# Turning the input of a chunk with two transposes of two columns each, and writing it to DRAM as two repeated halves

## Chip, core and metric

The kernel runs on one core of one Trainium2 chip. The metric is the device time of one execution in microseconds (us). TensorE is called PE below, VectorE DVE, ScalarE ACT, GpSimd POOL and SyncE SP, as in the profile; SP issues all of the DMAs here except for the table gather, which POOL issues.

## What is computed

The program is the forward pass of a recommender model with three parts that are added up: a linear part, a small dense network (three layers) and a cross network ("CIN") of three layers. The part that matters here is the cross network.

```python
x_embeds = emb_W[fld, discrete_x]                       # (1024, 26, 16)
x0 = concatenate([x_embeds, dense_x[:, :, None] * dense_proj], axis=1)   # (1024, 39, 16)
xj = x0
p_list = []
for W in (cin_W0, cin_W1, cin_W2):
    cin_out = einsum('bcd,bnd,fcn->bfd', xj, x0, W)
    p_list.append(cin_out.sum(axis=-1))                 # summed over d
    xj = cin_out
cin_logits = concatenate(p_list, axis=1) @ cin_out_W + cin_out_b
return linear_logits + dnn_logits + cin_logits
```

Each column d of the 16 is treated like each other one, and the result is a sum over d. So the order in which the columns d stand inside a tile does not matter for the result.

## The kernel before

**Tiles and chunks.** The 1024 rows are cut into 8 tiles of 128. Each tile has 16 columns d, and a chunk is one group of DG = 4 of them, so 4 x 128 = 512 (CW) columns: NC = 32 chunks, numbered n, four to a tile. The x of a chunk is a matrix of 39 fields by 512 columns. The cross network of a chunk is made as products of pairs of fields: DVE multiplies an operand R (fields shifted) by an operand S, giving Qb; ACT rounds it to the high part QHb; DVE subtracts to get the low part QLb; PE then multiplies the high and low parts with weights (lines 466 to 477, and 483 to 485 for a shorter group). DVE works one chunk ahead of PE.

**How x gets there.** The path that the change touches runs over four engines for each chunk n from 1 to 31:

- ACT, `spread_x` (line 620): copies the embeddings E of a tile into EX, laid out as d, then fields. The fields stand there twice, so 78 (XR) values for each d, with two copies for each call. A call takes 4, 8 or 12 columns d.
- PE, `x_transpose` (line 432): four transposes, one for each d, each of 78 columns of EX; they fill 78 x 512 of the PSUM bank psX.
- ACT, `empty_xt` (line 635): copies psX into X, 78 x 512 in SBUF.
- SP, `factors` (line 337): writes X to the DRAM tensor XD with one DMA (78 rows of 2 KB), waits until it has landed (`x_out`, line 345), and then reads the operands S, R, TRS and TQ back from XD with its rows repeated and shifted. The second copy of the fields in XD lets a shifted read run past field 38 without a wrap.

**Order.** All of SP's DMAs are issued in one program order, chunk by chunk. The R operands are single-buffered over the chunks: the read for chunk n waits for DVE's product of chunk n - 1 (line 352). So SP goes round one loop for each chunk: the write of X, the wait for it, two reads of S and a small third one, R, TRS, TQ, R and R. On PE and ACT the work besides the products (transposes, the dense network's layers, the copies) is put by hand into slots between the groups of products (`slots`, line 70, and the tables SPREAD and REST). The DMAs of chunk n + 1 thus lie beside PE's work on chunk n or earlier.

Of the kernel before, what the change touches and what calls it, by code (L numbers as in the profile page):

```python
# [5 lines left out]
P = 128  # L6
# [4 lines left out]
N = NS + ND  # L11
D = 16
# [4 lines left out]
DG = 4  # L17
NG = D // DG
CW = DG * P
# [15 lines left out]
PW = 2 * P  # L35
BIGS = 3
NE = N + TOP + 1
XR = 2 * N
# [69 lines left out]
def build(nc, table, discrete_x, dense_x, params, W1, W2, W3, w0, w1c, w2c, consts, out):  # L108
# [7 lines left out]
    with ExitStack() as ctx:  # L116
        def sb(name, shape, dt=fp32):
            return ctx.enter_context(nc.sbuf_tensor(name, shape, dt))

        def pb(name):  # L120
            return ctx.enter_context(nc.psum_tensor(name, [P, 512], fp32))

        def sem(name):
            return ctx.enter_context(nc.semaphore(name))

        ident = sb("ident", [P, P])
# [9 lines left out]
        idx = sb("idx", [P, NT, NS], i32)  # L136
        dns = sb("dns", [P, NT, ND])
        E = [sb(f"E{p}", [P, EW, SW]) for p in range(2)]
        EX = sb("EX", [P, D, XR])
        ED = sb("ED", [P, K0 * P])  # L140

        AH = sb("AH", [KM, KT + 1, P], fr)
# [12 lines left out]
        A0H = sb("A0H", [P, K0, PW], fr)  # L155
        A0L = sb("A0L", [P, K0 - 1, PW], fr)

        X = [sb(f"X{p}", [XR, CW]) for p in range(2)]
        S = [sb(f"S{p}", [KM, 2, CW]) for p in range(2)]
        TRS = sb("TRS", [P, 2, CW])  # L160

# [17 lines left out]
        half = sb("half", [P, PW])  # L179
# [18 lines left out]
        psX = pb("psX")  # L198
# [12 lines left out]
        x_out = sem("x_out")  # L211
# [38 lines left out]
        ex_done = sem("ex_done")  # L250
# [3 lines left out]
        xt_free = sem("xt_free")  # L254
# [31 lines left out]
        def shared(n):  # L286
            return n - SWITCH + 1 if n >= SWITCH else 0
# [4 lines left out]
        def view(tile, width, offset, *dims):  # L292
            return bass.AP(tile, offset, [[width, P], *dims])

        def rows_from(x, first, step):
            return bass.AP(x, first * CW, [[CW, N], [step * CW, RPT], [1, CW]])
# [21 lines left out]
        @block.sync  # L318
        def _(sp):
            sp.dma_start(idx[:, :, :], discrete_x.rearrange("(p t) f -> p t f", t=NT)).then_inc(idx_in, 16)  # L320
            sp.dma_start(prm[:, :], params[:, :]).then_inc(prm_in, 16)
            for j in (0, 2, 1):
                sp.dma_start(w2raw[:, VPART[j], :], w2c[:, VPART[j], :]).then_inc(w2_in[j], 16)
            for j in range(3):
                m = slice(j * ND, (j + 1) * ND)
                sp.dma_start(w1raw[:, m, :], w1c[:, m, :]).then_inc(w1_in[j], 16)
            sp.dma_start(ident[:, :], consts[:, :]).then_inc(id_in, 16)
            sp.dma_start(dns[:, :, :], dense_x.rearrange("(p t) f -> p t f", t=NT)).then_inc(dns_in, 16)
            sp.dma_start(w0a[:, :, :], w0[:, 0, :, :]).then_inc(w0_in, 16)
            sp.dma_start(w0b[:, :, :], w0[:, 1, :, :]).then_inc(w0_in, 16)  # L330
            sp.dma_start(d1raw[:, :, :].rearrange("p k (h c) -> p (k h) c", c=CW),
                         W1.rearrange("q p c -> p q c")).then_inc(d_in[0], 16)
            sp.dma_start(d2raw[:, :, :], W2.rearrange("q p c -> p q c")).then_inc(d_in[1], 16)
            sp.dma_start(d3raw[:, :, :].rearrange("p (q k) c -> p q (k c)", k=2),
                         W3.rearrange("q p c -> p q c")).then_inc(d_in[2], 16)

            def factors(n):
                x, s = XD[n % 2], S[n % 2]
                sp.wait_ge(xt_free, n)
                if n >= 3:  # L340
                    sp.wait_ge(mul_done, 4 * n - 4)
                if n - 2 >= SWITCH:
                    sp.wait_ge(tb_in, 32 * shared(n - 2))
                sp.dma_start(x[:, :], X[n % 2][:, :]).then_inc(x_out, 16)
                sp.wait_ge(x_out, 16 * n)
                for v in range(2):
                    sp.dma_start(s[0:KR, v, :], rows_from(x, RPT * v, 0)).then_inc(s_in[n % 2], 16)
                if n >= SWITCH:
                    sp.dma_start(s[KR:KM, :, :], bass.AP(x, 2 * XE * CW, [[2 * CW, XE], [CW, 2], [1, CW]])).then_inc(s_in[n % 2], 16)
                for g in (0, "s", 1, 2):  # L350
                    if n >= 2:
                        sp.wait_ge(mul_done, 4 * n - 4 + POS[g] + 1)
                    if g == "s" and n >= SWITCH:
                        if n == SWITCH:
                            sp.wait_ge(bt_ps, 3)
                        for first in (1, 1 + TS, 1 + 2 * TS):
                            sp.dma_start(TRS[first:first + LP + 1, :, :],
                                         bass.AP(x, 2 * XE * CW, [[2 * CW, LP + 1], [TOP * CW, 2], [1, CW]])
                                         ).then_inc(r_in[NB], 16)
                        sp.wait_ge(ql_done, 4 * (n - 1) + POS["s"] + 1)  # L360
                        for first, count in ((0, XR), (XR, N)):
                            sp.dma_start(TQ[first:first + count, 1, :], x[0:count, :]).then_inc(tb_in, 16)
                    elif g == "s":
                        for j in range(2):
                            sp.dma_start(TRS[j:KR:RPT, 0, :], x[TOP + j:TOP + j + N, :]).then_inc(r_in[NB], 16)
                    else:
                        sp.dma_start(R[0:KR, g, :], rows_from(x, RPT + 2 * RPT * g, 1)).then_inc(r_in[g], 16)
                        if n >= SWITCH:
                            sp.dma_start(R[KR:KM, g, :], x[g:g + 2 * XE:2, :]).then_inc(r_in[g], 16)

            sp.wait_ge(set_done, 4)
            for n in range(1, NC):
                factors(n)
            sp.wait_ge(fin_sb, 1)
            sp.dma_start(out.rearrange("(p t) o -> p (t o)", t=NT), res[:, :]).then_inc(out_st, 16)
            sp.wait_ge(out_st, 16)
# [18 lines left out]
        def _(pe):  # L395
# [4 lines left out]
            for m in range(VP):  # L400
                last = mm(psX[:, m:m + 1], w2raw[:, 2 * VD + m, :], prm[:, CO + 2:CO + 3], start=True, stop=True)
# [4 lines left out]
            for n in range(N):  # L406
# [3 lines left out]
                last = mm(tbank[n // TB][:, j:j + VW], w1raw[:, n, :], Vx[:, :], start=True, stop=True)  # L410
# [21 lines left out]
            def x_transpose(n):  # L432
                g = n % NG
                if n < NG:
                    pe.wait_ge(ex_done, min(g, 2))
                else:
                    pe.wait_ge(ex_done, 2 * (n // NG) + min(g, 1) + 1)
                if n > 1:
                    pe.wait_ge(xt_free, n - 1)
                for d in range(DG):  # L440
                    last = nc.tensor.transpose(psX[0:XR, d * P:(d + 1) * P], EX[:, g * DG + d, :], ident[:, :])  # L441
                last.then_inc(xt_full, 1)

            def dnn_transpose(t):
# [68 lines left out]
            pe.wait_ge(ef_dve, 2)  # L513
            direct(S1, psD)
            x_transpose(1)
            pe.wait_ge(a_lo, 3)
            pe.wait_ge(bt_hi, 2)
# [14 lines left out]
            low_products(0, 1)  # L532

            run = {"xt": x_transpose, "dn": dnn_transpose, "out": outputs, "bt": turned_tail}

            def logits(t):
# [36 lines left out]
        def _(act):  # L573
            copy = nc.scalar.copy
# [45 lines left out]
            def spread_x(t, d0, nd):  # L620
                p = t % 2
                act.wait_ge(emb_in[p], 16 * NS * (t // 2 + 1))
                act.wait_ge(dense_done, t + 1)
                d = slice(d0, d0 + nd)
                for half in (slice(0, N), slice(N, XR)):
                    last = copy(EX[:, d, half], E[p][:, 0:N, d].rearrange("b n d -> b d n"))
                last.then_inc(ex_done, 1)

            def spread_dnn(t):
                p = t % 2  # L630
# [4 lines left out]
            def empty_xt(n):  # L635
                act.wait_ge(xt_full, n)
                if n >= 3:
                    act.wait_ge(x_out, 16 * n - 32)
                copy(X[n % 2][:, :], psX[0:XR, :]).then_inc(xt_free, 1)

            def empty_dnn(t):
                act.wait_ge(dn_full, t + 1)
# [92 lines left out]
        def _(dve):  # L735
# [18 lines left out]
            def linear_sum(t):  # L754
                p = t % 2
                dve.wait_ge(emb_in[p], 16 * NS * (t // 2 + 1))
                dve.wait_ge(dense_done, t + 1)
                nc.vector.tensor_reduce(lsum[:, t:t + 1], view(E[p], EW * SW, D, [SW, N]), AX.X,
                                        ALU.add).then_inc(lin_done, 1)
# [7 lines left out]
            tt(shift[:, :], shift[:, :], prm[:, AT[6]:AT[9]], ALU.add).then_inc(aff, 1)  # L767
            nc.vector.tensor_reduce(bias[:, :], prm[:, SC:PJ], AX.X, ALU.add).then_inc(aff, 1)
            dve.wait_ge(row_ps, 1)
            for j in range(2):  # L770
# [5 lines left out]
                dve.wait_ge(v_mul, j + 1)  # L776
                nc.vector.tensor_reduce(Vx[:, m], w2raw[:, m, :], AX.X, ALU.add).then_inc(v_sum, 1)
            dve.wait_ge(dns_in, 16)
# [315 lines left out]
```

## Time and profile before

| | us |
|---|---|
| median of 3 runs | 471.8 |
| lowest and highest of the runs | 471.32, 472.5 |
| the profiled execution's own time | 471.85 |
| its span, from the first to the last instruction | 470.0 |
| PE busy in the span | 445.1 |
| DVE busy | 385.5 |
| ACT busy | 248.0 |
| mean granted TensorE clock, share of full speed | 0.993 |

A row of the profile gives the engine, the line of the program and the tiles that it writes and reads (out<-in), then how often it ran, its busy time and the mean of one. PEld is the weight load that belongs to each matmul; it overlaps with PE. What stands behind an arrow is what ended the idle time before. SPq is SP's queue of DMA issues: a row's time there is the issue, not the transfer. A busy PE is not a PE at its peak, since the ends of matmuls are modelled; the distance from one start to the next is the better measure of what a matmul costs.

### The profile page before, as it was taken

How to read it: one execution, taken by the hardware profiler on the slowest of the kernel's cores; microseconds unless marked ns; L12 is line 12 of the kernel's file. 1: busy time of each engine (PE TensorE's matmuls, PEld its weight loads, DVE VectorE, ACT ScalarE, POOL GpSimd, SP SyncE). 2: the span in 40 equal slices, each digit the busy share in tenths (PEclk: the TensorE clock that was granted, in tenths of full speed). 3: DMA queues.
4: the chain of work that ended last, by engine and by line, in shares of the span. 5: the costliest groups of instructions: out<-in, count | busy, mean ns of one | idle time of the engine just before them, and what ended most of it. 6: DMA issues, size and time to landing. Idle time of an engine off the chain costs nothing.

```text
span 470.0 us, 6740 instructions
## 1 busy us (share of the span) xinstructions
PE 445.1 (95%) x2429; PEld 385.6 (82%) x2429; DVE 385.5 (82%) x441; ACT 248.0 (53%) x360; POOL 246.9 (53%) x213
## 2 busy tenths in 40 slices
PE   2998999889999999799999999999999999999996
PEld 2996876778888888688888887888888878888985
DVE  5458989998887988978898999798879999678772
ACT  1246666646564474547645574647535575455440
POOL 5777878878787877777707782587500000000000
PEclk9999999999999999899999999999999999999998
DMA  8972642354646666666556555565555455433400
GB/s 307 389 286 36 180 121 77 98 160 120 170 129 163 166 167 168 168 171 163 141 160 172 139 150 167 163 168 143 156 164 158 154 162 164 137 120 116 135 1 0
DMA packets 44103, 71.77 MB, mean 153 GB/s; under 512 B 8884, under 2 KB 12596, under 8 KB 44069
## 3 DMA queue, kind: packets, MB, share of 16 engines
q1 hardware_dynamic: 37413, 69.51, 46.6%
q0 software_dynamic: 6656, 1.82, 5.8%
q8 instruction: 19, 0.31, 0.3%
q14 instruction: 15, 0.12, 0.1%
HBM read 66.34 MB, written 4.96 MB: 152 GB/s over the span
## 4 chain that ended last, share of the span: by engine, by line
PE 64%; DVE 9%; DMA 8%; ACT 8%; issue 5%; SPq 5%; DVEq 0%; ACTq 0%
PE psA L466 6%; PE psA L467 6%; PE psB L471 6%; PE psB L468 6%; PE psB L477 6%; PE psA L476 6%; PE psO L502 6%; PE psO L505 5%; PE psO L504 5%; DVE Qb L872 5%; DMA XD<-X 3%; DMA R<-XD 2%; ACT QHb L653 2%; PE psA L410 2%; PE psX L441 2%
## 5 line engine op out<-in xcount | busy, mean ns | idle before, releaser
L388 POOL DMA_INDIRECT E<-in_table,idx x208 | 246.6, 1186 | 89.1 <-issue 62.4
L653 ACT CAST QHb<-Qb 127x1024 fp32r<-127x1024 f32 (+1 forms) x95 | 99.9, 1051 | 174.5 <-DVE Qb L872 173.2
L882 DVE TENSOR_TENSOR QLb<-Qb,QHb 127x1024 fp32r<-127x1024 f32 (+1 forms) x95 | 116.1, 1231 | 15.7 <-ACT QHb L653 15.3
L872 DVE TENSOR_TENSOR Qb<-R,S 127x1024 f32<-127x1024 f32 (+1 forms) x93 | 113.6, 1221 | 17.4 <-PE psB L477 14.4
L466 PE MATMUL psA<-QHb,AH 127*128 127x512 f32 (+1 forms) x192 | 77.0, 401 | 4.5 <-ACT QHb L653 3.6
L476 PE MATMUL psA<-QLb,AH 127*128 127x512 f32 (+1 forms) x192 | 75.4, 393 | 0.1
L467 PE MATMUL psA<-QHb,AL 127*128 127x512 f32 (+1 forms) x192 | 75.5, 393 | 0.0
L471 PE MATMUL psB<-QHb,BL 127*128 127x512 f32 (+1 forms) x192 | 75.1, 391 | 0.0
L468 PE MATMUL psB<-QHb,BH 127*128 127x512 f32 (+1 forms) x192 | 75.1, 391 | 0.0
L477 PE MATMUL psB<-QLb,BH 127*128 127x512 f32 (+1 forms) x192 | 75.0, 390 | 0.0
L466 PEld LDWEIGHTS psA<-QHb,AH 127*128 127x128 f32 (+1 forms) x192 | 36.4, 190 | 13.6 <-ACT QHb L653 3.7
L468 PEld LDWEIGHTS psB<-QHb,BH 127*128 127x128 f32 (+1 forms) x192 | 36.3, 189 | 8.0
L471 PEld LDWEIGHTS psB<-QHb,BL 127*128 127x128 f32 (+1 forms) x192 | 36.2, 188 | 8.0
L467 PEld LDWEIGHTS psA<-QHb,AL 127*128 127x128 f32 (+1 forms) x192 | 36.5, 190 | 6.7
L476 PEld LDWEIGHTS psA<-QLb,AH 127*128 127x128 f32 (+1 forms) x192 | 36.2, 188 | 6.9 <-DVE QLb L942 0.3
L477 PEld LDWEIGHTS psB<-QLb,BH 127*128 127x128 f32 (+1 forms) x192 | 36.2, 188 | 6.1
L502 PE MATMUL psO<-A0H,W1H 128*128 128x256 f32 x128 | 37.0, 291 | 4.0 <-ACT A L659 2.4
L502 PE MATMUL psO<-A1H,W2H 128*128 128x256 f32 x128 | 36.3, 284 | 0.0
L504 PE MATMUL psO<-A1L,W2H 128*128 128x256 f32 x128 | 36.2, 283 | 0.0
L505 PE MATMUL psO<-A1H,W2L 128*128 128x256 f32 x128 | 36.2, 283 | 0.0
L879 DVE TENSOR_TENSOR TH<-TQ,TH 39x1024 fp32r<-39x1024 f32 x26 | 31.8, 1223 | 4.9 <-ACT TH L650 4.3
L505 PE MATMUL psO<-A0H,W1L 128*128 128x256 f32 x128 | 35.1, 285 | 0.0
(164 smaller groups left out, 704.1 us busy)
## 6 DMA issues: line engine op xcount, KB each, us to landing
R<-XD SPq DMA_DIRECT2D x93, 234.0 KB
S<-XD SPq DMA_DIRECT2D x62, 234.0 KB
TRS<-XD SPq DMA_DIRECT2D x78, 80.0 KB
XD<-X SPq DMA_DIRECT2D x31, 156.0 KB
TQ<-XD SPq DMA_DIRECT2D x26, 156.0 KB
E<-in_table,idx POOLq DMA_INDIRECT x208, 3.8
w1raw<-in_w1c SPq DMA_DIRECT2D x3, 832.0 KB, 11.5
d1raw<-in_W SPq DMA_DIRECT2D x1, 2048.0 KB, 19.0
```

The lines of the kernel that those rows point to most:

```text
L388: pool.indirect_dma_start(E[p][:, ND + f, :], None, table, bass.IndirectOffsetOnAxis(ap=idx[:, t, f:f + 1], axis=0), element_offset=f * V ...
L466: mm(a[:, :], AH[p, k, :], h, start=k == 0, stop=False)
L467: mm(a[:, :], AL[p, k, :], h, start=False, stop=False)
L468: mm(b[:, :], BH[p, k, :], h, start=k == 0, stop=False)
L471: mm(b[:, :], BL[p, k, :], h, start=False, stop=False)
L476: mm(a[:, :], AH[p, k, :], l, start=False, stop=k == KT - 1)
L477: last = mm(b[:, :], BH[p, k, :], l, start=False, stop=k == KT - 1)
L502: mm(ps[:, 0:PW], w, xh[:, k, :], start=k == 0, stop=False)
L505: last = mm(ps[:, 0:PW], v, xh[:, k, :], start=False, stop=k == kk - 1)
L653: copy(grouped(c, g, QHb, QHs)[p, :, :], grouped(c, g, Qb, Qs)[p, :, :]).then_inc(qh_done, 1)
L872: last = tt(Qb[g][p, :, :], R[p, g:g + 1, :].broadcast_to([p.stop, 2, CW]), S[c % 2][p, :, :], ALU.mult)
L882: last = tt(grouped(c, g, QLb, QLs)[p, :, :], grouped(c, g, Qb, Qs)[p, :, :], grouped(c, g, QHb, QHs)[p, :, :].bitcast(fp32), ALU.subtract)
```

## The change

EX holds each field once, with two columns d side by side: 78 columns of EX are the 39 fields of one d and then the 39 fields of the next. One transpose then turns two columns d, and a chunk takes two transposes instead of four. psX holds 78 x 256: rows 0 to 38 are two of the four columns d, rows 39 to 77 the two others. X has 78 x 256. SP writes it with two DMAs instead of one: each takes one half of X's rows (39) and writes it twice, as rows 0 to 38 and as rows 39 to 77 of XD, into one half of XD's columns. XD has the same shape and the same bytes as before, with the four columns d in another order; what is read back from it is unchanged. `x_out` counts 32 for each chunk instead of 16.

```diff
-        EX = sb("EX", [P, D, XR])
+        EX = sb("EX", [P, D * N])
...
-        X = [sb(f"X{p}", [XR, CW]) for p in range(2)]
+        X = [sb(f"X{p}", [XR, PW]) for p in range(2)]
...
-                sp.dma_start(x[:, :], X[n % 2][:, :]).then_inc(x_out, 16)
-                sp.wait_ge(x_out, 16 * n)
+                for h in range(2):
+                    sp.dma_start(bass.AP(x, h * PW, [[CW, N], [N * CW, 2], [1, PW]]),
+                                 X[n % 2][h * N:(h + 1) * N, :].rearrange("p (a c) -> p a c", a=1).broadcast_to([N, 2, PW])
+                                 ).then_inc(x_out, 16)
+                sp.wait_ge(x_out, 32 * n)
...
-                for d in range(DG):
-                    last = nc.tensor.transpose(psX[0:XR, d * P:(d + 1) * P], EX[:, g * DG + d, :], ident[:, :])
+                for d in range(0, DG, 2):
+                    first = (g * DG + d) * N
+                    last = nc.tensor.transpose(psX[0:XR, d // 2 * P:(d // 2 + 1) * P], EX[:, first:first + XR], ident[:, :])
...
-                d = slice(d0, d0 + nd)
-                for half in (slice(0, N), slice(N, XR)):
-                    last = copy(EX[:, d, half], E[p][:, 0:N, d].rearrange("b n d -> b d n"))
-                last.then_inc(ex_done, 1)
+                copy(EX[:, d0 * N:(d0 + nd) * N].rearrange("b (d n) -> b d n", n=N),
+                     E[p][:, 0:N, d0:d0 + nd].rearrange("b n d -> b d n")).then_inc(ex_done, 1)
...
-                    act.wait_ge(x_out, 16 * n - 32)
-                copy(X[n % 2][:, :], psX[0:XR, :]).then_inc(xt_free, 1)
+                    act.wait_ge(x_out, 32 * n - 64)
+                copy(X[n % 2][:, :], psX[0:XR, 0:PW]).then_inc(xt_free, 1)
```

## Rows read from the trace of the kernel before

**Rows 1.** Stages: window, length, busy (x instructions) by engine, PEclk, DMA share, GB/s.

```profile
97.80:190.00 92.20, 92.00 (x506) 79.15 (x506) 79.69 (x83) 51.74 (x73) 73.92 (x61) 1.00 0.58 156
190.00:200.00 10.00, 7.64 (x32) 6.26 (x31) 8.98 (x10) 5.37 (x8) 7.87 (x8) 0.83 0.59 164
200.00:462.00 262.00, 260.34 (x1465) 226.42 (x1464) 220.20 (x230) 140.70 (x196) 90.22 (x76) 1.00 0.50 143
```

**Rows 2.** PE's waits: line and what it waited for; us in all, times, longest.

```profile
PE psA L466 <- ACT QHb L653: 3.6, 5, 1.6
...
PE psO L502 <- ACT A L659: 2.4, 1, 2.4
```

**Rows 3.** Timeline of PE around one group of transposes: start, us, instruction.

```profile
202.25 0.39 PE L477 MATMUL psB<-QLb,BH 127*128 127x512 f32 x1
202.48 0.60 PE L441 MATMUL psX<-ident,EX 128*78 128x128 f32 x4
202.84 0.48 PE L483 MATMUL psA<-TH,AH 117*128 117x512 f32 x1
203.15 0.40 PE L484 MATMUL psB<-TH,BH 117*128 117x512 f32 x1
```

**Rows 4.** The transposes alone in two windows: PE busy (x), PEld busy (x), PEclk, DMA.

```profile
97.50:192.70 95.20, 4.81 (x32) 3.63 (x32) 1.00 0.58 157
200.00:430.00 230.00, 10.81 (x72) 8.19 (x72) 1.00 0.54 155
```

**Rows 5.** Groups by shape: xcount | busy us, mean ns of one | idle before.

```profile
L639 ACT COPY X<-psX 78x512 f32<-78x512 f32 x31 | 17.8, 573 | 1.1 <-PE psX L441 1.1
...
L626 ACT COPY EX<-E 128x468 f32<-128x468 f32 x14 | 13.9, 1047 | 0.0
...
L626 ACT COPY EX<-E 128x156 f32<-128x156 f32 x16 | 6.7, 469 | 0.0
...
L612 ACT CAST BH<-psD 117x256 fp32r<-117x256 f32 x1 | 0.4, 368 | 0.0
```

**Rows 6.** Chain of waits, early: start, us, what (chunk 1's data).

```profile
42.30 2.11 DMA XD<-X
...
46.22 4.06 DMA R<-XD
```

**Rows 7.** Timeline of ACT, DVE and PE on the way to PE's longest gap.

```profile
131.68 2.02 ACT L626 COPY EX<-E 128x468 f32<-128x468 f32 x2
...
134.56 0.57 ACT L639 COPY X<-psX 78x512 f32<-78x512 f32 x1
...
143.89 1.23 DVE L872 TENSOR_TENSOR Qb<-R,S 127x1024 f32<-127x1024 f32 x1 [1.74 <-DMA R<-XD]
...
172.18 1.97 ACT L626 COPY EX<-E 128x468 f32<-128x468 f32 x2
...
175.12 1.22 DVE L879 TENSOR_TENSOR TH<-TQ,TH 39x1024 fp32r<-39x1024 f32 x1 [1.85 <-ACT TH L650]
...
192.73 0.39 PE L502 MATMUL psO<-A0H,W1H 128*128 128x256 f32 x1 [2.36 <-ACT A L659]
```

**Rows 8.** Timeline of SP's issues: one loop, and the last write of X.

```profile
145.91 0.30 SPq L344 DMA_DIRECT2D XD<-X  x1
149.32 1.66 SPq L347 DMA_DIRECT2D S<-XD  x2
...
153.02 1.07 SPq L357 DMA_DIRECT2D TRS<-XD  x3
...
157.86 0.30 SPq L344 DMA_DIRECT2D XD<-X  x1
...
428.70 0.30 SPq L344 DMA_DIRECT2D XD<-X  x1
```

**Rows 9.** The page's DMA queues: packets, MB, share of 16 engines' span.

```profile
q1 hardware_dynamic: 37413, 69.51, 46.6%
q0 software_dynamic: 6656, 1.82, 5.8%
```

## Prediction

> **What bounds the kernel now.** I read the stages first. From 97.8 to 190 us PE is busy for 92.0 of 92.2 us, and from 200 to 462 us for 260.3 of 262; between them lies a gap with a lower clock [rows 1]. PE's waits say the same: the largest on ACT's QHb (3.6 us in five pieces, all before 98 us) and one of 2.36 us on ACT's L659 [rows 2]. So from about 98 us on, time taken off PE's order is time off the end, as long as three others keep up. DVE is busy for 84% of the stage from 200 us (220.2 of 262 [rows 1]). ACT has much room. The third is SP, which no busy figure shows: its timeline must be read. There one loop of a chunk, from a write of X to the next, takes 11.95 us (145.91 to 157.86) with the issues in between back to back [rows 8], while the 22 loops from 145.91 to 428.70 take 282.8 us, 12.85 each. SP thus has only 0.9 us a chunk to spare, and the change lengthens SP's loop. That is the point to weigh.
>
> **PE: half of the transposes.** Around a group of four, the start of L477 and that of L484 are 0.90 us apart, with two 512-column matmuls between them that take 0.23 each (L477 to the first transpose) [rows 3]. The group costs 0.90 - 0.46 = 0.44 us, 0.11 for each transpose. Two fewer save 0.22 us a chunk. The instructions that stay have the same shape. 18 groups lie from 200 to 430 us and 8 from 97.5 to 192.7 (72 and 32 transposes [rows 4]). After the gap: 18 x 0.22 = 4.0 us on the path. The Trainium skill speaks of a smaller price (TensorE: Matmul & The Clock Gate, Back-to-back issue gap): a stream of weight loads and matmuls of 128 columns runs at about 81 ns each. By that figure the two would be worth 0.16 us, and the 18 chunks an estimated 2.9 us. The row is of this very instruction, so I stay with 0.11 us.
>
> **ACT: EX once, X half as wide.** Each spread of 12 columns d is a pair of copies 128x468 of 1.05 us (2.0 for the pair); one remains, of the same shape, so 1.0 us is saved; of a pair 128x156 of 0.47 us some 0.4 is saved [rows 5, 7]. X goes from 78x512 at 0.573 us to 78x256; the nearest row with 256 columns out of PSUM is 0.368 [rows 5]: 0.2 saved. Most of this lies beside PE's work and is worth nothing. It counts where ACT is the late one, on the way to PE's gap at 190 us. There the trace shows this: the EX pair at 131.68, behind it the copy of X at 134.56, then DVE waits 1.74 us for R out of that X, until 143.89. After that DVE and ACT hand each other work until the EX pairs at 171 to 174, for which DVE waits 1.85 us at 175.12, and until 192.73 PE waits 2.36 us for ACT [rows 7]. So the gap's end is set by these two, not by PE. It moves by -1.0 (EX) - 0.2 (X) before 143.89 and by -1.0 - 0.4 (both pairs) before 175.12: -2.6 us, if the data keep up.
>
> **SP and the DMAs: two writes.** The bytes written are the same, in pieces of 1 KB instead of 2. Neither a write with a repeated source nor its issue is in the trace, so I bound them. Issue: 0.30 us for the write of X now; reads of 3 dimensions from 0.36 (TRS, three in 1.07 us) to 0.83 (S, two in 1.66 us) [rows 8]. The TRS read has the same form, rows with two repeats, so I take 0.36 for the second issue. Transfer: the queue's packets take 46.6% x 16 x 470 / 37413 = 94 ns for 1858 bytes on average, the gather's 5.8% x 16 x 470 / 6656 = 66 ns for 273 [rows 9]; on the line between, 97 ns for 2 KB and 79 for 1 KB. 78 x 97 = 7.6 us against 156 x 79 = 12.3 us of engine time, over 16 engines 0.47 and 0.77: +0.3 us. On an empty queue the write now takes 2.1 us [rows 6], in the tight loop 3.4 (145.91 to 149.32 [rows 8]): there 1.3 us of earlier R reads lie ahead of it, under which the second issue fits. So in the tight loop I take +0.4 us. Its bounds are 0 (each half is ready sooner, all hidden) and 1.4 us (both issues at 0.83, nothing hidden: 2 x 0.83 - 0.30). The loop becomes 11.95 + 0.4 = 12.35, PE's chunk 12.85 - 0.22 = 12.63: SP stays ahead, with 0.3 us instead of 0.9. What is queued behind the longer wait on SP: the reads of S, R, TRS and TQ of the same chunk, and DVE waits for those.
>
> Where SP is waited for, the longer write is on the path. Chunk 1's data come straight through it (42.30, then R at 46.22, which lands at 50.28 [rows 6]): +0.4 - 0.2 for the copy of X = +0.2 us, carried on until PE's bound stage. Chunk 8's write before 143.89: +0.4. So the gap's end moves by +0.2 - 2.6 + 0.4 = -2.0 us. PE reaches the gap 0.2 - 8 x 0.22 = -1.6 us off, so the gap shrinks from 2.36 to about 2.0 us and I leave its lower clock where it is.
>
> DVE's code is untouched, and the wider counts of `x_out` cost nothing: the same waits with other numbers.
>
> **Sum.** 471.85 (the profiled execution, 0.05 above the median; its span is 470.0) - 2.0 - 4.0 = 465.9 us, 1.25% less.
>
> **Rivals.**
> A, the SP loop becomes the pace (slower). One mechanism: the second write costs more than the 0.9 us that SP has. From an increment of 0.9 us on, 22 loops take longer than now. At the bound of 1.4: 22 x (13.35 - 12.85) = +11 us; I allow 3 us of it for an earlier start and for loads that are ahead, so about 480 us. For it: the loop without any gap [rows 8]. Against it: in that loop the write waits 1.3 us behind reads anyway, which hides a second issue. One rule of the Trainium skill speaks for it (DMA: Bandwidth & Descriptors, Rules for kernel authors): two transfers to disjoint halves of the partitions serialize, and one should be used. By that the halves gain nothing; no row here shows it. Chance 0.08.
> B, SP takes part of the gain. At an increment of 0.75 us the loop is 12.70, and 22 of them are 3.3 us shorter than now: 471.85 - 3.3 = 468.5 us. For it: the 0.3 us that I leave SP is less than the error of my increment. Chance 0.2.
> C, the lower clock goes. The stage from 190 to 200 us has a granted clock of 0.83 [rows 1], that is 3.4 us at 1.2 GHz of the two levels 1.2 and 2.4, which lost 1.7 us; it fell behind PE's gap of 2.36 us, whereas after the gaps of up to 1.6 us before 98 us it stands at 1.00 [rows 2, 4]. If the gap shrinks enough: 465.9 - 1.7 = 464.2 us. Against it: I get a gap of 2.0. Chance 0.2.
> D, a new gap. X's data come late once in the tight loops from 146 to 200 us, PE stops as it does at 190 now, and the clock falls: 2.4 + 1.7 on top, 470.0 us. Chance 0.1.
>
> **How the numbers follow.** Forecast 0.42, A 0.08, B 0.2, C 0.2, D 0.1. The forecast's own range is 464.8 (a 1 us longer lead of ACT at the gap) to 467.2 (2.9 instead of 4.0 from PE). The range of 8 in 10 has C and B whole and reaches to D: 463.2 to 470.4. A measurement can tell 0.3% here, 1.4 us: faster is below 470.4, slower above 473.2. Faster: 0.42 + 0.2 + 0.2 and half of D, less some of each for what I have not seen: 0.78. Same: the other half of D and a part of B: 0.11. Slower: A and a worse D: 0.11.
>
> **What would show it.** PE: x_transpose groups of 0.22 us instead of 0.44, 62 transposes instead of 124. ACT: 16 copies fewer at L626, X at about 0.37 us. SP: two issues of X of about 0.36 us each, and a tightest loop of 12.3 to 12.4 us; at 12.8 or more, A or B. DVE: more waits on R or TRS out of XD would speak for B or D. The stage at 190 to 200 us: a granted clock at full speed would mean C. The prediction is wrong if PE has new waits after 200 us, or if the write of X on an empty queue takes over 3 us.

## The result, and the profile after

The changed kernel takes 466.86 us (median of 6 runs, 465.52 to 467.32) where the kernel before takes 471.93 beside it (6 runs, 471.32 to 472.5): a ratio of 0.9885, interval 0.9865 to 0.9905. The forecast was 465.9 us in a range of 463.2 to 470.4. The profiled execution is one of the shorter ones: 465.68 us, its span 463.9 us (before: 471.85 and 470.0).

Stages of the changed kernel: window, length, busy (x instructions) of PE, PEld, DVE, ACT and POOL, granted clock of PE, DMA share, GB/s. They answer to [rows 1].

```profile
97.80:190.00 92.20, 90.90 (x490) 77.27 (x490) 80.90 (x84) 47.59 (x70) 73.30 (x63) 1.00 0.58 154
190.00:200.00 10.00, 8.44 (x49) 7.41 (x50) 9.16 (x10) 6.21 (x9) 7.92 (x7) 1.00 0.59 163
200.00:456.00 256.00, 254.10 (x1414) 220.20 (x1413) 218.48 (x229) 130.97 (x187) 89.60 (x74) 1.00 0.52 147
```

PE is still what bounds both long stages. The gap is still in the middle one, but the granted clock there reads 1.00 instead of 0.83. What of that is the change's is a question of its own, below.

PE's timeline around one group of transposes (start, us, instruction), the place of [rows 3]:

```profile
199.54 0.39 PE L481 MATMUL psB<-QLb,BH 127*128 127x512 f32 x1
199.77 0.38 PE L445 MATMUL psX<-ident,EX 128*78 128x128 f32 x2
199.91 0.48 PE L487 MATMUL psA<-TH,AH 117*128 117x512 f32 x1
200.22 0.39 PE L488 MATMUL psB<-TH,BH 117*128 117x512 f32 x1
```

From L481 to L488 it is 0.68 us where it was 0.90: 0.22 less, with two transposes less. The groups by shape (xcount | busy us, mean ns of one | idle before), as in [rows 5]:

```profile
L445 PE MATMUL psX<-ident,EX 128*78 128x128 f32 x62 | 11.9, 273 | 0.7 <-ACT EX L628 0.7
L641 ACT COPY X<-psX 78x256 f32<-78x256 f32 x31 | 11.2, 360 | 1.1 <-PE psX L445 1.1
L628 ACT COPY EX<-E 128x468 f32<-128x468 f32 x7 | 7.4, 1051 | 0.0
...
L628 ACT COPY EX<-E 128x156 f32<-128x156 f32 x8 | 3.7, 466 | 0.0
```

There are 62 transposes (124 before), and the EX copies are 15 of these two shapes instead of 30, at the same price each. Next DVE and PE on the way to the gap (start, us, instruction, idle time and what ended it), as in [rows 7]:

```profile
143.89 1.23 DVE L874 TENSOR_TENSOR Qb<-R,S 127x1024 f32<-127x1024 f32 x1 [1.93 <-DMA R<-XD]
...
174.10 1.22 DVE L881 TENSOR_TENSOR TH<-TQ,TH 39x1024 fp32r<-39x1024 f32 x1 [0.54 <-ACT TH L652]
```

```profile
191.56 0.39 PE L506 MATMUL psO<-A0H,W1H 128*128 128x256 f32 x1 [1.81 <-ACT A L661]
```

The first wait of DVE is where it was (143.89, and 1.93 instead of 1.74 us long). The second has gone from 1.85 to 0.54 us and its instruction starts 1.02 us earlier. The gap of PE ends 1.17 us earlier and is 0.55 us shorter. SP's issues in the loop of [rows 8] (start, us of issue):

```profile
146.23 0.73 SPq L345 DMA_DIRECT2D XD<-X  x2
149.68 1.67 SPq L350 DMA_DIRECT2D S<-XD  x2
...
153.37 1.08 SPq L360 DMA_DIRECT2D TRS<-XD  x3
...
158.21 0.31 SPq L345 DMA_DIRECT2D XD<-X  x1
```

The pair of writes takes 0.73 us of issue (0.30 for the one before), but the loop is 158.21 - 146.23 = 11.98 us, with 11.95 before.

### The profile page after: what moved, and what is told of

Same layout as the page of the kernel before. It is cut to its first block, busy times and chain, and to the rows that moved or that the text cites. A ratio compares the mean times of both kernels' runs of the same rounds, so it can differ in the third digit from the quotient of the medians.

```text
span 463.9 us, 6631 instructions
## 1 busy us (share of the span) xinstructions
PE 437.8 (94%) x2367; PEld 377.5 (81%) x2367; DVE 385.4 (83%) x441; ACT 231.8 (50%) x344; POOL 246.0 (53%) x213
## 4 chain that ended last, share of the span: by engine, by line
PE 72%; DVE 11%; ACT 6%; issue 5%; DMA 4%; SPq 2%; DVEq 0%; ACTq 0%
PE psA L480 7%; PE psA L470 7%; PE psB L481 7%; PE psA L471 7%; PE psB L475 7%; PE psB L472 7%; PE psO L506 6%; PE psO L509 6%; PE psO L508 5%; DVE Qb L874 4%; ACT QHb L655 2%; PE psA L413 2%; PE psB L413 2%; DMA R<-XD 2%; DMA w2raw<-in_w2c 2%
## 5 line engine op out<-in xcount | busy, mean ns | idle before, releaser
L481 PE MATMUL psB<-QLb,BH 127*128 127x512 f32 (+1 forms) x192 | 75.0, 391 | 0.0
L506 PE MATMUL psO<-A0H,W1H 128*128 128x256 f32 x128 | 36.8, 289 | 5.2 <-issue 1.9
L481 PEld LDWEIGHTS psB<-QLb,BH 127*128 127x128 f32 (+1 forms) x192 | 36.2, 188 | 6.0
L506 PE MATMUL psO<-A1H,W2H 128*128 128x256 f32 x128 | 36.3, 284 | 0.0
L661 ACT ACTIVATE A<-psO,shift,scale 128x256 f32<-128x256 f32 x56 | 31.2, 560 | 8.5 <-PE psO L509 8.5
```

Of the source, the lines that this page charges most:

```text
L481: last = mm(b[:, :], BH[p, k, :], l, start=False, stop=k == KT - 1)
L506: mm(ps[:, 0:PW], w, xh[:, k, :], start=k == 0, stop=False)
```

## Experiments

The kernel before ran beside each group of experiments; every ratio is to it. What is compared are the changes of time and the ratios.

### The three parts, one at a time

e0_after is the changed kernel once more, to have it beside the others.

> The changed kernel once more, beside the others. Theory: 465.5 to 467.4 us; runs whose stage behind PE's gap at about 190 us keeps the clock at full come out at about 465.6, the others at about 467.2.

Measured: 467.86 us (5 runs), 0.9904 [0.9871, 0.9938].

e1_four_turns takes PE's part back: each of the two transposes is done twice, into the same place.

```diff
-                for d in range(0, DG, 2):
+                for d in (0, 2, 0, 2):
```

> The changed kernel, but each pair of transposes is done twice (four transposes a chunk, as before the change; the second pair writes what the first wrote). ACT's and SP's parts stay changed. My theory, that PE sets the pace behind 192 us: 18 groups x 0.22 = 4.0 us come back, and PE's gap at 190 us shrinks to about 0.5 us since PE arrives 8 x 0.22 later while its end stays; the clock stays at full: 469.6 us. Rival, that the gain came from ACT's shorter chain and the clock: within 1 us of the changed kernel, 466 to 467.5 us.

Measured: 469.80 us (10 runs), 0.9964 [0.9942, 0.9985]. That is 1.9 us over e0_after, and by the ratios 0.0060 x 471.6 = 2.8 us. The time is near the theory's 469.6, but from a base that is 2 us higher: PE's part is real, at 2 to 3 us of the 4.0 forecast. A reason for the rest is in the trace. From one group of transposes to the next, 14 of the 17 stretches behind 200 us are 0.20 to 0.25 us longer than in the changed kernel, as they should be; but PE's two waits on that way (L506), which are 1.9 us in the changed kernel, are 0.7 here.

e2_act_twice takes ACT's part back: each copy into EX and X is made a second time, into tiles that nobody reads.

```diff
-                copy(EX[...], E[p][...]).then_inc(ex_done, 1)
+                for ex in (EX, EX2):
+                    last = copy(ex[...], E[p][...])
+                last.then_inc(ex_done, 1)
...
-                copy(X[n % 2][:, :], psX[0:XR, 0:PW]).then_inc(xt_free, 1)
+                for out in (X, X2):
+                    last = copy(out[n % 2][:, :], psX[0:XR, 0:PW])
+                last.then_inc(xt_free, 1)
```

> The changed kernel, but ACT does each copy to EX and each copy to X twice, the second time into a tile that nobody reads, so that ACT's part of the change is undone and PE's and SP's stay. My theory, that ACT's copies are on the way to the end of PE's gap at 190 us: this end moves back by the 1.2 us that it had moved, the clock falls behind a gap of about 3 us in each run: 468.3 us. Rival, that ACT has cover everywhere: 466.0 to 467.2 us.

Measured: 470.20 us (10 runs), 0.9957 [0.9939, 0.9975], 2.3 us over e0_after. The increment is the theory's (2.4), though its base was too low. PE's waits in this kernel (line and what it waited for; us, times, longest), the second of the two waits of DVE named above, and the stage around the gap:

```profile
PE psO L506 <- ACT A L665: 2.7, 1, 2.7
```

```profile
176.68 1.22 DVE L885 TENSOR_TENSOR TH<-TQ,TH 39x1024 fp32r<-39x1024 f32 x1 [1.76 <-ACT TH L656]
```

```profile
185.00:200.00 15.00, 12.33 (x63) 10.13 (x62) 13.31 (x16) 8.05 (x12) 11.68 (x11) 0.89 0.62 167
```

With ACT's copies doubled DVE's wait is 1.76 us again (1.85 before, 0.54 in the changed kernel), and PE's gap 2.7 us. So most of ACT's gain does arrive, by way of this gap, as the prediction had it.

e3_two_writes is the third part alone: the kernel before, whose X is written by two repeated writes (here both from rows 0 to 38, since its X holds the fields twice).

```diff
-                sp.dma_start(x[:, :], X[n % 2][:, :]).then_inc(x_out, 16)
-                sp.wait_ge(x_out, 16 * n)
+                for h in range(2):
+                    sp.dma_start(bass.AP(x, h * PW, [[CW, N], [N * CW, 2], [1, PW]]),
+                                 X[n % 2][0:N, h * PW:(h + 1) * PW]... .broadcast_to([N, 2, PW])
+                                 ).then_inc(x_out, 16)
+                sp.wait_ge(x_out, 32 * n)
```

> The kernel before, but X is written to DRAM by the changed kernel's two DMAs (39 rows each, written twice, one half of the columns each) instead of one DMA of 78 rows. SP's part of the change alone; PE and ACT do what they did before. By the step of the prediction (0.4 us a loop, under PE's cover but on the way of chunks 1 and 8): 472.5 us, and a tightest loop of SP of 12.35 us. By the trace of the changed kernel, whose tightest loop is 11.98 us: 471.9 us, as before, and 11.95 to 12.0. Rival A, that the second write is dear: above 473.5 us.

Measured: 474.32 us (10 runs), 1.0052 [1.0032, 1.0071]: 2.5 us more, three times the 0.8 us that the prediction gives the second write in its sum (0.4 at chunk 1 and 0.4 at chunk 8). The trace shows late data at chunk 6. SP's issues (start, us), and DVE's products (start, us, idle time before and what ended it):

```profile
107.99 0.73 SPq L345 DMA_DIRECT2D XD<-X  x2
111.55 1.66 SPq L350 DMA_DIRECT2D S<-XD  x2
```

```profile
118.38 1.25 DVE L875 TENSOR_TENSOR Qb<-R,S 127x1024 f32<-127x1024 f32 x1 [1.72 <-issue]
...
145.64 1.22 DVE L875 TENSOR_TENSOR Qb<-R,S 127x1024 f32<-127x1024 f32 x1 [3.14 <-DMA R<-XD]
```

From the first write of chunk 6 to the first read behind it 3.56 us go by (before: 2.14, in the same place). On an otherwise empty queue the pair should have taken some 2.4 us, as it does at chunk 8 (2.47). Why not here?

### A packet of the queue "instruction" in the middle of the write

In the trace of e0_after chunk 6's pair takes 4.36 us, and the DMA queues from 110.62 to 112.1 us show what it waits for (GB/s in 40 slices of this window; packets, MB, share of 16 engines by queue):

```profile
GB/s 15 0 0 0 0 0 0 0 0 0 0 0 0 0 28 0 0 28 0 0 28 0 0 28 0 0 28 0 0 28 0 15 0 0 0 0 0 0 0 0
...
q1 hardware_dynamic: 7, 0.01, 3.0%
```

Only 7 packets of the writes are left. They go one after another, 0.11 us apart, as they would if all of them lay on one DMA engine (the trace doesn't name it), and the first of them starts at 111.2 us, when one packet of 16 KB of the queue called "instruction", which starts at 110.2 us, has just ended. In each trace there are 19 such packets, one in some 22 us. Over the kernels with two writes:

```
kernel                 packet at   chunk 6: first write to first read of S
e12_two_writes_waits   106.0 us    2.40 us
e8_two_writes_waits    106.4       2.42
e1_four_turns          109.1       3.81
e3_two_writes          109.2       3.56
e7_waits               109.5       3.67
e11_two_writes         109.7       3.60
e0_after               110.2       4.36
e6_relu_first          110.5       4.37
changed kernel         111.2       2.24 (the second read of S is issued 0.5 us late)
e2_act_twice           111.8       2.12
```

(The write begins at 107.8 to 108.8 us in each.) Where the packet falls within the 2.4 us behind the write's start, the write takes 1.2 to 2.2 us longer. In the kernel before it starts at 110.1 us, when the last data of the single write (begun at 108.43) are already on their way, and that write took 2.14 us; so this trace doesn't show what the packet does to a single write. To see whether this is what two writes cost, the packet was moved. If the packets are PE's code, more PE instructions ahead move them; 48 waits on a semaphore that is long set cost nothing where PE waits 9.3 us for weights anyway.

```diff
             pe.wait_ge(prm_in, 16)
+            for _ in range(48):
+                pe.wait_ge(prm_in, 16)
             pe.wait_ge(w2_in[2], 16)
```

> The changed kernel with 48 more waits on PE, all on a semaphore that has long been set when PE, at its very start, waits 9.4 us for w2raw anyway. They cost no time there; what they move is the place at which a packet of 16 KB on the DMA queue named 'instruction' is fetched (19 in a run, one in some 22 us, whose number and spacing fit PE's code). Theory (collision): in the trace of the changed kernel run once more, e0_after, this packet came at 110.2 us, in the middle of chunk 6's two writes of x, and the last 7 packets of the writes then went one after another until 112.1 us; with 48 more PE instructions it comes some 4 us earlier, while SP waits for a free buffer, the write and its wait of chunk 6 take about 2.2 us, DVE finds chunk 6's data there (wait under 0.4 us), the gap of PE at 190 us ends some 0.9 us earlier, and the kernel takes 0.5 to 1.5 us less than the changed kernel: a ratio to the kernel before of 0.986 to 0.989 where e0_after has 0.990. Rival (two writes are slow in themselves): chunk 6's write takes 3.5 to 4.4 us again and the ratio stays at 0.990. Rival (the packet isn't PE's): it stays at 108.8 to 111.5 us.

Measured: 466.42 us (4 runs), 0.9866 [0.9825, 0.9906]. In this kernel the packet came at 109.5 us, within the write again (3.67 us), so the time is the changed kernel's and the run tells nothing apart.

> The kernel before with the changed kernel's two repeated writes alone (e3_two_writes, which took 1.0052 of the kernel before) and the 48 waits on PE of e7_waits. Theory (collision): e3's loss of 2.5 us comes mostly from the code packet at 109 us, which held chunk 6's write up (3.56 us from its first issue to the end of its wait), so that the data of chunks 6 to 8 came late; with the packet some 4 us earlier the write takes about 2.2 us and the kernel 472.0 to 472.8, a ratio of 1.001 to 1.003, near the 0.4 to 0.6 us that the prediction gave SP's step. Rival (two writes are slow in themselves): 474, a ratio of 1.005.

Measured: 473.39 us (10 runs), 1.0021 [0.9997, 1.0045]. Here the packet did move, to 106.4 us, and the write took 2.42 us. The ratio fell as the theory said, but the intervals of e3 and e8 overlap. So both were run again, beside each other, with a control.

> The kernel of e3_two_writes once more (the kernel before with the two repeated writes alone), beside e12_two_writes_waits and e9_before_waits in more rounds, since the first comparison with and without the waits was made in two sessions: 1.0052 [1.0032, 1.0071] without them, 1.0021 [0.9997, 1.0045] with them. Theory (code packet in chunk 6's write): 1.004 to 1.006, and over 1 us more than e12. Rival (two writes are slow in themselves): the same as e12, both 1.002 to 1.005.

> The kernel of e8_two_writes_waits once more, beside e11. Theory (code packet): 1.001 to 1.003, over 1 us less than e11, with the packet before chunk 6's write and that write with its wait at about 2.4 us. Rival: the same as e11.

> The kernel before with the 48 waits on PE alone: what the waits do where there is one write. In the trace of before the packet comes at 109.9 us, when the one write (108.4 us on) is nearly through, and the write with its wait takes 2.14 us. Theory: within 0.5 us of the kernel before (ratio 0.999 to 1.001). Rival: the waits, by where they put this and the other 18 packets, are worth 1 us by themselves (0.998 or less), and then e12's gain over e11 isn't the two writes' own.

Measured: e11 473.68 us, 1.0029 [1.0013, 1.0045]; e12 473.41 us, 1.0031 [1.0013, 1.0049]; e9 471.78 us, 0.9995 [0.9981, 1.0008]. The waits by themselves do nothing that the medians show, and with or without them two writes cost the same 1.4 to 1.5 us by the ratios. In the two traces the packet makes its difference; SP's issues of e11 and e12, and where PE's gap ends:

```profile
108.65 0.73 SPq L345 DMA_DIRECT2D XD<-X  x2
112.25 1.66 SPq L350 DMA_DIRECT2D S<-XD  x2
```

```profile
195.66 0.58 PE L505 MATMUL psO<-A0H,W1H 128*128 128x256 f32 x1 [2.53 <-ACT A L662]
```

```profile
108.26 0.73 SPq L345 DMA_DIRECT2D XD<-X  x2
110.66 1.66 SPq L350 DMA_DIRECT2D S<-XD  x2
```

```profile
193.72 0.38 PE L506 MATMUL psO<-A0H,W1H 128*128 128x256 f32 x1 [2.54 <-ACT A L663]
```

In e12 the gap ends 1.94 us earlier than in e11, and its span is 471.1 instead of 472.7. But the medians don't follow. So the theory that this packet is why two writes cost time falls as it was stated: it holds for single traced executions, and how often the packet meets the write in the others isn't settled. The medians hide one thing. Executions differ in their mean granted clock (0.995 or more, or 0.993 or less; see rival C below), and of the higher kind are 5 of 12 in e11, but 2 of 11 in e12. Compared with executions of the kernel before of the same kind (mean times, higher and lower clock), two writes cost 1.6 and 1.8 us in e11 and 1.4 and 1.1 in e12, 2.2 and 1.9 in e3 and 0.6 and 0.8 in e8, and the waits alone make 0.2 and 0.4 us less (e9). A part of the cost may thus be the packet's, which isn't shown; some 1 us stays without it.

### How much room SP has

e4_4_more_writes and e4_2_more_writes are the changed kernel with four or two more writes of the same kind in each chunk, into a tensor of their own, waited for with the two that matter. They add bytes as well as issues, so these runs don't tell the one from the other.

```diff
+                for h in range(4):      # 2 in the other kernel
+                    sp.dma_start(bass.AP(XZ, ...), X[n % 2][h % 2 * N:(h % 2 + 1) * N, :]....).then_inc(x_out, 16)
-                sp.wait_ge(x_out, 32 * n)
+                sp.wait_ge(x_out, 96 * n)
```

> The changed kernel with four more writes of 78 KB in each chunk, into a tensor that nobody reads, waited for together with x's own two: a dose for the prediction's rival A, by which SP's loop becomes the pace. Four issues of about 0.36 us add 1.4 us to the write's issue time and some 312 KB to each chunk's traffic. By the prediction's point from which rival A decides (a loop longer by 0.9 us costs PE about that in each of 24 chunks) the kernel takes 480 us or more. If the earlier R reads still hide the issues, as they hid the second issue (the loop of chunk 8 is 11.98 us, before 11.95), only the transfer counts, some 1.2 us of it, and the time is 468 to 472.

Measured: 493.27 us (4 runs), 1.0444 [1.0392, 1.0496]. PE now waits more often and longer (for QHb 4.2 us in 5 pieces in the changed kernel, for QLb 0.7 in one); its waits in this kernel:

```profile
PE psA L476 <- ACT QHb L661: 10.5, 12, 1.7
...
PE psO L512 <- issue: 6.3, 2, 3.6
...
PE psA L486 <- DVE QLb L890: 3.7, 4, 1.8
```

> The changed kernel with two more writes of 78 KB in each chunk (the four of e4_4_more_writes gave 1.0444, with SP's loop of chunk 8 at 12.97 us, before 11.95). By the prediction's rival A, a loop longer by 0.9 us is the point from which SP is the pace: here the loop should come to about 12.5 us (+0.5), under that point, so PE should lose little of it: 467 to 472, a ratio of 0.990 to 1.000. If instead each addition to SP's loop costs PE in every chunk, without a threshold, the time lies half way between the changed kernel and e4_4: 479 to 481, a ratio of 1.015 to 1.019.

Measured: 478.02 us (4 runs), 1.0127 [1.0101, 1.0152]: 11.2 us over the changed kernel's 466.86, under the expected half way but far above what a free 0.5 us would give. One of its loops, SP's issues, and DVE's waits in it (line and what it waited for; us, times, longest):

```profile
280.47 0.73 SPq L347 DMA_DIRECT2D XD<-X  x2
281.25 0.86 SPq L351 DMA_DIRECT2D XZ<-X  x2
284.24 1.67 SPq L356 DMA_DIRECT2D S<-XD  x2
...
293.07 0.73 SPq L347 DMA_DIRECT2D XD<-X  x2
```

```profile
DVE TQ L876 <- DMA TRS<-XD: 5.8, 10, 1.3
```

Of its 22 loops 15 lie between 12.2 and 12.8 us, and DVE waits ten times for TRS, which in the changed kernel isn't among its seven largest waits: SP's data come late more often. The 11.9 us between the two spans (475.8 and 463.9) are 4.6 us before the write at 150.79 (146.23 in the changed kernel), where each early write is longer, and 7.4 us in the 22 loops behind it (283.6 against 276.2).

But SP doesn't set the pace of each chunk. SP itself still waits for DVE in these loops. Its two largest such waits in the 22 loops (line and what it waited for; us, times, longest), before, in the changed kernel and in this one:

```profile
SPq L362 <- DVE TH L879: 17.9, 9, 2.8
SPq L367 <- DVE Qb L872: 10.4, 18, 1.0
```

```profile
SPq L365 <- DVE TH L881: 7.3, 4, 2.2
SPq L370 <- DVE Qb L874: 6.3, 12, 1.0
```

```profile
SPq L376 <- DVE Qb L880: 6.9, 13, 0.9
SPq L371 <- DVE TH L887: 2.0, 1, 2.0
```

All its waits for DVE together are 32.9, 17.5 and 10.1 us. And from the first product of one chunk to that of the next PE needs, in 18 of the 23 chunks behind 149 us, what it needs in the changed kernel, within 0.05 us. The loss stands at single places, where PE stops; and behind three of these stops the granted clock is lower, which it is nowhere in the changed kernel's trace before 460 us. PE's three stops, and the stages behind them (columns as in the stages above):

```profile
131.07 0.59 PE L451 MATMUL psX<-ident,EX 128*78 128x128 f32 x2 [1.95 <-ACT EX L634]
...
198.36 0.39 PE L512 MATMUL psO<-A0H,W1H 128*128 128x256 f32 x1 [2.61 <-ACT A L667]
...
291.60 0.55 PE L512 MATMUL psO<-A0H,W1H 128*128 128x256 f32 x1 [2.05 <-issue]
```

```profile
130.00:135.00 5.00, 3.93 (x12) 3.15 (x13) 3.83 (x5) 2.17 (x7) 3.77 (x4) 0.66 0.73 195
...
200.00:205.00 5.00, 5.00 (x19) 4.02 (x18) 3.93 (x5) 2.01 (x3) 4.35 (x3) 0.72 0.75 193
290.00:295.00 5.00, 3.40 (x14) 3.24 (x15) 4.50 (x6) 2.10 (x2) 0.53 (x1) 0.66 0.76 200
```

A stage of 5 us at 0.66 loses some 1.7 us (0.34 x 5). Three times that (the second is 0.94 from 195 us and 0.72 from 200) is 5.1 of the 11.9 us. The other executions fit: their mean granted clock is 0.986 to 0.989 (0.975 to 0.981 with four more writes), that of the changed kernel's 0.992 to 0.997.

### Going on from there: the relu first

At the gap that is left PE waits for ACT's A (L661), and that relu stands on ACT behind the rounding (QHb) of the next chunk. e6_relu_first puts it first in slot 4 of the chunks behind JOIN (`serve` is the loop over JOBS that stood there).

```diff
+                    early = k == 4 and n > JOIN and all(kind == "out" for kind, *which in JOBS[n, k])
+                    if early:
+                        serve(n, k)
                     if n + 1 < NC and n != JOIN and k in (0, 1, 2, 4):
                         round_high(n + 1, n + 1, {0: 0, 1: "s", 2: 1, 4: 2}[k])
...
+                    if not early:
+                        serve(n, k)
```

> The changed kernel, with ACT's relu of an interleaved layer served ahead of the next chunk's rounding in slot 4 of the chunks behind JOIN, where it was behind it. It aims at what the change left of PE's gap: at 191.6 us PE still waits 1.8 us for ACT's A0/A output, which stands in ACT's queue behind the QHb of the next chunk. If that order is what ends last, the gap is under 0.4 us, the clock isn't lowered behind it, and the kernel takes 463 to 465, a ratio of 0.982 to 0.986. Rival: the QHb that is now later makes PE wait at the chunk's start (18 times up to 0.7 us), and the time is that of the changed kernel or more, up to 475.

Measured: 465.02 us (4 runs), 0.9840 [0.9794, 0.9886]. The stage in which the gap was:

```profile
190.00:200.00 10.00, 10.00 (x57) 8.69 (x56) 9.49 (x11) 5.10 (x9) 7.87 (x8) 1.00 0.72 195
```

PE's gap is gone: it was the order on ACT. Against the kernel before this is the largest gain of all; against the changed kernel the median is 1.8 us lower, but the intervals overlap, so that it is faster than that one too is likely and not shown.

## Why the prediction was right

**The bound and PE's step.** Right. The prediction took 0.22 us a chunk from [rows 3], and the same place after shows 0.90 - 0.68 = 0.22. That the price fits so well has some luck in it: of the two matmuls that it subtracted at 0.23 us each, the second takes 0.31 to the next start (202.84 to 203.15), so that the group of four takes 0.36 us, 0.09 for each. But the two that stay take 0.14, and the two that went thus 0.22. The Trainium skill (TensorE: Matmul & The Clock Gate, Back-to-back issue gap) would by its 81 ns for a matmul of 128 columns have made it an estimated 0.16 us; the trace differs.

Not all 18 of these savings reach the end. From one group to the next PE needs 0.20 to 0.25 us less than before in 15 of the 17 stretches behind 200 us, and the same within 0.03 us in the other two; in one of these a wait of PE went from 1.0 to 1.2 us. From the end of PE's gap to the end of the span it was 470.0 - 192.73 = 277.3 us and is 463.9 - 191.56 = 272.3. Of these 5.0 us, 1.7 are the clock between 190 and 200 us, so 3.3 are left of the 4.0. The experiment that puts PE's transposes back gives 1.9 to 2.8 us.

**The gap's end.** The mechanism was right, its size not borne out. It was to move by -2.0 us and moved by -1.17. The two waits of DVE that the prediction named behave differently. The one at 175.12 us fell from 1.85 to 0.54 us, since EX is one copy now (1.76 with the copies doubled): that is the term of -1.0 - 0.4, and it came. The one at 143.89 stayed, and with it the term of -1.2 + 0.4 came to 0: R's data did not come sooner. Between lie chunk 6, whose reads end later though the write starts 0.33 us sooner, and chunk 7 behind it. This is one trace of each kernel, and the place scatters by more than what is missing. In e0_after, the changed kernel again, where the packet meets chunk 6's write, the gap ends later than before the change:

```profile
193.91 0.38 PE L506 MATMUL psO<-A0H,W1H 128*128 128x256 f32 x1 [1.83 <-ACT A L661]
```

And in e9, the kernel before with nothing but the waits, it ends at 193.55.

**SP's write.** The issue was right (0.36 for the second; 0.73 - 0.30 = 0.43 measured), the transfer not. The prediction had +0.3 us for it, from 7.6 and 12.3 us of engine time. The DMA queue at chunk 8's write, before (from 135.9 to 136.9 us) and after (from 136.0 to 137.2; packets, MB, share of 16 engines):

```profile
q1 hardware_dynamic: 91, 0.16, 51.5%
```

```profile
q1 hardware_dynamic: 182, 0.16, 46.2%
```

That is 51.5% x 16 x 1.0 = 8.2 us before and 46.2% x 16 x 1.2 = 8.9 after, 0.04 us more over 16 engines. The packets of half the size took half the time, 49 ns on average instead of some 90; the 79 ns of the prediction came from a line through the gather's packets, which are another queue's. In the tight loop of [rows 8] the prediction took +0.4 us, 12.35; the trace has 11.98. That one loop is a kind one: over chunks 9 to 31 it is 3.13 us on average from the write to the first read of S before and 3.39 after, 0.26 more.

On an empty queue the pair costs a little in more places than the two that were counted, chunks 1 and 8: chunks 3, 4 and 6 find the queue empty too. From the write to the first read at chunks 1, 3, 4, 6 and 8 it is 2.12, 2.07, 2.02, 2.14 and 2.01 us before, and 2.22, 2.44, 2.20, 2.24 and 2.18 after, 0.9 us in sum; in e12, where both writes read the same 39 rows, 2.45, 2.41, 2.39, 2.40 and 2.39, 1.7 us in sum. That is near the 1.4 us that e11 and e12 measure, but that all five lie on the path no row shows: between the traces of e9 and e12 the gap's end differs by 0.17 us only. The price of two writes alone is thus 1.0 to 2.5 us by four measurements against 0.8 in the sum; for the change, whose own pair is the quicker one, it is probably less. The Trainium skill (DMA: Bandwidth & Descriptors, Rules for kernel authors) says that two transfers to disjoint halves of the partitions serialize. The trace agrees so far that the two halves are nowhere quicker than the one: 0.1 to 0.4 us slower on the empty queue, 0.26 in the loops behind it.

**SP's room.** The prediction let SP's room shrink from 0.9 to 0.3 us a loop and took SP for harmless as long as some was left. The shrinking came: SP's waits for DVE in the 22 loops fell from 32.9 to 17.5 us, 1.5 and 0.8 us a loop. Taken as room, that is more than the prediction left. What the doses show to be wrong is the use of it. With two more writes most loops are 12.2 to 12.8 us, about the 12.63 that the prediction gives PE's chunk, and SP still waits for DVE; yet the kernel takes 11.2 us more. Rival A, by which each of 22 loops would be longer, is not how it goes. What the trace shows is nearer to rival D: PE stops at single places, and behind three of the stops the clock is lower. The changed kernel has none of it before its end, so the prediction's result doesn't hang on this step. Rival B, by which SP takes part of the gain, is not shown either: the changed kernel's median lies between its 468.5 and the forecast, but the loop's increment was 0.26 us on average and not 0.75.

**The clock, rival C.** In the profiled execution it came true, a granted clock of 1.00 instead of 0.83 behind the gap, and it makes 1.7 of the 6.2 us between the two profiled executions. But nothing shows that it is the change's. In e3 and in e12 the gap is 2.5 us long; in e3 the clock in this stage is 1.00, in e12 0.83:

```profile
190.00:200.00 10.00, 7.45 (x39) 6.06 (x38) 8.91 (x11) 5.28 (x8) 7.87 (x8) 1.00 0.63 181
```

```profile
190.00:200.00 10.00, 7.46 (x32) 6.08 (x31) 8.94 (x10) 5.86 (x9) 7.02 (x7) 0.83 0.62 173
```

Of 67 executions of the kernel before beside the experiments 24 had a mean granted clock of 0.995 to 0.996 and the others 0.992 or 0.993, and in each of the three sessions the first took 1.3 to 1.8 us less on average. Of the changed kernel's six, two had 0.996 or 0.997 (465.60 on average) and four less (467.08). What decides between the two is not known from these runs. Without it the spans of the two traces differ by 6.2 - 1.7 = 4.5 us: 1.2 at the gap's end and 3.3 behind it, where the forecast had 2.0 and 4.0. Executions of the same kind of clock say the same: those of e0_after average 3.9 us (higher clock) and 4.6 us (lower) less than those of the kernel before beside it.

**The sum.** No new gap with a fallen clock is in the trace after; behind 200 us the longest wait of PE before its last instructions went from 1.0 to 1.2 us (L506). So the time came out 1.0 us above the forecast: 0.8 us less at the gap's end and 0.7 less behind it than forecast, and some 0.5 us the other way, which is less than the interval's half width (0.2%, 0.9 us). That the profiled execution, 465.68 us, lies within 0.2 us of the forecast is luck: it has 1.7 us from the clock, which the sum left out, in place of 1.5 that the sum counted and that didn't come.

The three parts don't add up exactly. Taken alone, PE's part is worth 1.9 to 2.8 us, ACT's 2.3 to 2.5, and two writes cost 1.0 to 2.5, which gives 1.7 to 4.3 us, while the whole is 3.7 (e0_after) to 5.1 us. The write alone was measured in its dearer form; the rest is open.

## What to carry to other kernels

An engine that only issues transfers has no busy figure; how much room it has is read from its own waits for the other engines. Room on average does not guard the single places where data come just in time: with two more writes SP still had some, and the kernel took 11.2 us longer, PE having stopped at a few places with a lower clock behind three of them. So a dose shows more than a threshold worked out from two averages. And before the change is credited with a difference between two profiled executions, look at what differs between executions of the same kernel: here the granted clock in one stage alone is 1.7 us, and the end of one gap scatters by 2 us.

## What the runs showed of the hardware that was not expected

One packet of 16 KB on the queue called "instruction", every 22 us or so, can hold up a write that SP waits for: where it met the pair of writes, the write took 3.6 to 4.4 us instead of 2.1 to 2.4, and in e0_after the last 7 packets came one by one behind it. Waits added at PE's start moved the first of these packets by 2 to 3 us (from 28.2 to 28.7 us without them to 25.7 to 26.2 with them), which fits code of PE. A packet of 1 KB of the write took half the time of one of 2 KB (49 and some 90 ns on average, small ones included). And two writes with repeated sources take 2.40 us when both read the same 39 rows (e12) but 2.18 to 2.24 in most chunks when they read 39 rows each (the changed kernel), for the same bytes; why was not tested.
